# Block-diagonal attention weights: compact transposes, a second buffer, and value products per quadrant in four phases

**Profile.** The page is one execution under the profiler, slowest core; times in us unless marked ns, Lnnn a source line. Parts: engine busy times, 40 slices in busy tenths (PEclk is TensorE's granted clock), DMA queues, the critical chain, the costliest instruction groups (busy, mean ns, idle before and its releaser), DMA issues.

```text
span 1440.6 us, 39287 instructions
## 1 busy us (share of the span) xinstructions
PE 1214.2 (84%) x14456; PEld 1108.5 (77%) x14457; DVE 945.1 (66%) x2400; ACT 429.6 (30%) x733; POOL 582.0 (40%) x694
## 2 busy tenths in 40 slices
PE   5988997979879979989796527999999999999930
PEld 4876886868768868868685427999999999999930
DVE  5998888998888888989878553333333333333336
ACT  3453433423423424333232212222222222222200
POOL 4452544552543455445513231050422513506645
PEclk9999998989989989989898758999999999999965
DMA  5310030030300300301201231121221221214338
GB/s 181 104 50 2 2 123 5 30 97 2 96 30 1 97 30 2 126 2 41 72 2 45 93 133 34 38 96 40 98 99 36 96 96 36 100 37 120 102 96 258
DMA packets 70206, 99.11 MB, mean 69 GB/s; under 512 B 6544, under 2 KB 62496, under 8 KB 68816
## 3 DMA queue, kind: packets, MB, share of 16 engines
q1 hardware_dynamic: 51472, 58.25, 12.6%
q0 software_dynamic: 8256, 29.76, 6.0%
q10 hardware_dynamic: 10368, 9.44, 1.9%
HBM read 60.55 MB, written 36.88 MB: 68 GB/s over the span
## 4 chain that ended last, share of the span: by engine, by line
PE 59%; DVE 27%; issue 7%; POOL 3%; ACT 2%; DMA 1%; DVEq 0%; POOLq 0%; SPq 0%; ACTq 0%
PE pM L1126 11%; PE pA L1113 10%; PE pS L1113 10%; PE pA L909 5%; DVE AT L1246 5%; PE pM L1012 4%; PE pY L976 4%; PE pA L892 4%; PE pY L1137 3%; PE pS L914 2%; DVE den L1271 2%; PE pM L1002 2%; DVE sm L1219 2%; DVE AT L1249 2%; DVE sm L1229 2%
## 5 line engine op out<-in xcount | busy, mean ns | idle before, releaser
L1582 DVE TENSOR_TENSOR YT<-pS,YT 128x704 f32<-128x704 f32 x72 | 64.2, 891 | 199.8 <-ACT YT L834 199.8
L674 ACT ACTIVATE work<-pA 128x512 f32<-128x512 f32 x224 | 131.4, 594 | 206.6 <-PE pA L892 149.8
L892 PE MATMUL pA<-hT_h,big 128*128 128x512 f32 x512 | 170.6, 404 | 5.8 <-ACT work L674 4.0
L1126 PE MATMUL pM<-big,hT_h 128*128 x864 | 160.3, 286 | 6.0 <-issue 4.0
L1113 PE MATMUL pA<-big,hC_h 128*128 x576 | 146.4, 336 | 1.1 <-DVE hC_l L1569 1.1
L1126 PEld LDWEIGHTS pM<-big,hT_h 128*128 128x128 f32 x864 | 134.9, 189 | 11.5 <-issue 9.5
L1113 PE MATMUL pS<-big,hC_h 128*128 x576 | 139.8, 325 | 0.0
L1246 DVE STREAM_TRANSPOSE AT<-sm 32x256 f32<-32x256 f32 x256 | 111.2, 434 | 29.3 <-PE pY L976 23.2
L1126 PE MATMUL pM<-big,hT_l 128*128 x432 | 121.6, 281 | 0.0
L892 PEld LDWEIGHTS pA<-hT_h,big 128*128 128x128 f32 x512 | 96.7, 189 | 31.0 <-ACT work L674 4.8
L1574 DVE TENSOR_TENSOR hT_l<-pY,hT_h 128x768 fp32r<-128x768 f32 x72 | 68.9, 958 | 75.5 <-ACT hT_h L677 75.5
(11 more groups left out here) (213 smaller groups left out, 3066.4 us busy)
## 6 DMA issues: line engine op xcount, KB each, us to landing
expert_rows<-zrow SPq DMA_DIRECT2D x8, 1152.0 KB, 6.7
YT<-dispatched_rows SPq DMA_DIRECT2D x72, 128.0 KB, 2.1
expert_rows<-YT ACTq DMA_DIRECT2D x72, 128.0 KB, 1.7
work<-w POOLq DMA_DIRECT2D x6, 1408.0 KB, 7.3
x_sb<-x SPq DMA_DIRECT2D x8, 512.0 KB, 7.4
xr<-x SPq DMA_DIRECT2D x8, 512.0 KB, 7.6
rows<-mod_rows SPq DMA_DIRECT2D x8, 512.0 KB, 8.8
x_after_attention<-x SPq DMA_DIRECT2D x8, 512.0 KB, 3.1
```

Of the source, the lines that this page charges most:

```text
L674: nc.scalar.activation(dst, src, ACT.Copy).then_inc(s_pe, 1)
L892: last = mm(pA[:, (KD + 7 * g + i) % 2, :], still, moving, start=(k == 0 and m == 0), stop=(k == KD - 1 and m == 2))
L1126: last = mm(pXY[:, 1, 0:D], still, moving, start=(c == 0 and m == 0), stop=(c == FC - 1 and m == 2))
L1582: v.tensor_tensor(hh[:, :, :], p13[1][:, :, 0:FF // 2], gg[:, :, :], ALU.mult).then_inc(s_mu, 1)
```

**Starting point.**

- time, three runs: 1445.8 us median, 1443.08 to 1445.95
- profiled execution: 1442.4 us, span 1440.6 us
- PE busy in the span: 1214.2 us (84%)
- DVE busy in the span: 945.1 us (66%)
- mean granted TensorE clock: 0.924
- chain that ended last, by engine: PE 59%, DVE 27%, issue 7%
- its lines of the transposes: L1246 5%, L1249 2%
- its line of the value products: L976 4%

**Task.**

```python
for lvl, (ql, kl, vl) in enumerate(qkvs):        # lvl n: q, k averaged, v summed over 2**n tokens
    if lvl == 0:
        S = einsum('bnid,bnjd->bnij', ql, kl)    # 16 x 16 blocks, causal inside a block
        A = exp(S - S.max(-1, keepdims=True))
        y = einsum('bnij,bnjd->bnid', A, vl)
    else:                                        # odd block of queries against the even block ahead
        S = einsum('bnid,bnjd->bnij', q2, k1b)
        A = exp(S - S.max(-1, keepdims=True))
        y = repeat(pad(einsum('bnij,bnjd->bnid', A, v1b)), 2 ** lvl, axis=1)
    Ysum += where(keep, y, 0); Asum += where(keep, A.sum(-1), 0)
out = (Ysum / (Asum + EPS)) @ w_out.T + b_out
```

**Modification.** Each head pair's score tiles are transposed by one instruction per level over all 128 partitions, tile by tile in place, into a compact buffer smT with two slots; the wait of the transposes reaches back two steps instead of one. Nothing is spread over block-diagonal matrices, and their clearing at the start is gone. A value product takes the 32 rows of one quadrant of V (32x64 weights) and the 32 columns of one tile (16 in one case), and the columns of the result are chosen by `landing`. There are 96 of them in a step, in four phases. In each phase neighbouring products stand in two quadrants with different output banks; between phases TensorE waits for its own last product of the phase before. The phases are issued one after the other where the 48 products stood.

```diff
@@ -157,8 +157,9 @@
         mx = sb("mx", [P, 2, UNITS * 2])
         rs = sb("rs", [P, UNITS, HEADS])
         rs_done = sb("rs_done", [P, UNITS, HEADS])
-        AT = sb("AT", [P, 2, 5 * 2, P])
-        MG = sb("MG", [P, 2, 2, P + 64])
+        WT = UNITS * 2 * 32
+        smT_all = sb("smT_all", [P, 2 * TT * D])
+        smT = smT_all[:, 0:4 * WT].rearrange("p (s e n) -> p s e n", s=2, e=2)
         YT = sb("YT", [P, 8, SEQ])
         YN_h, YN_l = (sb("YN_" + n, [P, 8, SEQ // 2], F32R) for n in "hl")
         den = sb("den", [HEADS, SEQ])
...
@@ -489,8 +491,6 @@
 
             rstd(0, mv1, rstd1, s_mv1, s_ve1, s_rs1)
             nc.gpsimd.memset(zrow[:, :], 0.0).then_inc(s_b0, 1)
-            nc.gpsimd.memset(AT[:, :, :, :], 0.0).then_inc(s_b0, 1)
-            nc.gpsimd.memset(MG[:, :, :, :], 0.0).then_inc(s_b0, 1)
             nc.gpsimd.memset(rs[:, :, :], 0.0).then_inc(s_b0, 1)
             nc.gpsimd.memset(ones[:, :], 1.0).then_inc(s_b0, 1)
 
...
@@ -954,28 +954,40 @@
                                 last = block(e, u, c, quad, q, k)
                     last.then_inc(s_sc[1], 1)
 
-            def products(b, g):
+            def landing(row, u, quad):
+
+                if u < TT:
+                    return row[:, u * P + quad * 32:u * P + (quad + 1) * 32]
+                level, n = (1, 2 * quad) if u == TT else ((2, 0), (2, 2), (3, 0), (4, 0))[quad]
+                wide = row.rearrange("p (n r s) -> p n r s", r=32, s=1 << level)
+                return wide[:, n:n + 1 if level == 4 else n + 2, 16:32, (1 << level) - 1]
+
+            def products(b, g, phase):
 
                 step = b * GROUPS + g
-                pe.wait_ge(s_at, 24 * step + 24)
-                pe.wait_ge(s_pe, job(b, g, 6) + 1)
-                if some(2 * step):
-                    pe.wait_ge(s_ye, 2 * step)
-                for c in range(2):
-                    for u in range(UNITS):
+                if phase == 0:
+                    pe.wait_ge(s_at, 4 * step + 4)
+                    pe.wait_ge(s_pe, job(b, g, 6) + 1)
+                    if some(2 * step):
+                        pe.wait_ge(s_ye, 2 * step)
+                else:
+                    pe.wait_ge(s_turn, 3 * step + phase)
+                pairs = ((0, 0), (1, 1)), ((1, 0), (0, 1)), ((2, 0), (3, 1)), ((3, 0), (2, 1))
+                for u in range(UNITS):
+                    for quad, c in pairs[phase]:
                         for e in range(2):
-                            val = V[:, g % 2, u, (2 * c + e) * DH:(2 * c + e + 1) * DH]
-                            row = pY[e * DH:(e + 1) * DH, c, :]
-                            if u < TT:
-                                dst, src = row[:, u * P:(u + 1) * P], AT[:, e, 2 * u + c, :]
-                            elif u == TT:
-                                dst = row.rearrange("p (n r s) -> p n r s", r=32, s=2)[:, :, 16:32, 1]
-                                src = AT[:, e, 2 * u + c, :]
-                            else:
-                                dst, src = row.rearrange("p (n s) -> p n s", s=4)[:, :, 3], MG[:, e, c, 0:P]
-                            last = mm(dst, val, src, start=(u == 0), stop=(u == UNITS - 1),
+                            rows_q = slice(quad * 32, (quad + 1) * 32)
+                            n = 16 if (u, quad) == (TT + 1, 3) else 32
+                            at = (2 * u + c) * 32
+                            last = mm(landing(pY[e * DH:(e + 1) * DH, c, :], u, quad),
+                                      V[rows_q, g % 2, u, (2 * c + e) * DH:(2 * c + e + 1) * DH],
+                                      smT[rows_q, g % 2, e, at:at + n],
+                                      start=(phase == 0 and u == 0), stop=(phase == 3 and u == UNITS - 1),
                                       skip_group_check=True)
-                    last.then_inc(s_y, 1)
+                        if phase == 3 and u == UNITS - 1:
+                            last.then_inc(s_y, 1)
+                if phase < 3:
+                    last.then_inc(s_turn, 1)
 
             def sums_transposed(b):
 
...
@@ -1064,11 +1076,13 @@
                         transposed_x(b + 1)
                     if g == 0:
                         if tail(b):
-                            products(b - 1, GROUPS - 1)
+                            for phase in range(4):
+                                products(b - 1, GROUPS - 1, phase)
                         if late(b):
                             count(b - 2)
                     elif head(b):
-                        products(b, g - 1)
+                        for phase in range(4):
+                            products(b, g - 1, phase)
                     if tail(b):
                         if g == 1:
                             broadcast_sums(b - 1)
...
@@ -1237,24 +1251,9 @@
                     dve.wait_ge(s_ex[level], 2 * step + e + 1)
                     tiles = sm[:, e, PIECES[level]].rearrange("p (u c r) -> p u c r", c=2, r=32)
                     v.tensor_reduce(rs[:, units, 4 * g + e:4 * g + e + 3:2], tiles, AX.X, ALU.add).then_inc(s_rs, 1)
-                    if some(2 * step):
-                        dve.wait_ge(s_y, 2 * step)
-                    for quad in range(4):
-                        q = slice(quad * 32, (quad + 1) * 32)
-                        flat = sm[q, e, :].rearrange("p (n r) -> p n r", r=32)
-                        if level == 0:
-                            v.transpose(AT[q, e, 0:2 * TT, quad * 32:(quad + 1) * 32],
-                                        flat[:, 0:2 * TT, :]).then_inc(s_at, 1)
-                            continue
-                        v.transpose(AT[q, e, 2 * TT:, quad * 32:(quad + 1) * 32],
-                                    flat[:, 2 * TT:2 * TT + 2, :]).then_inc(s_at, 1)
-                        if quad < 2:
-                            dst = MG[q, e, :, quad * 64:(quad + 1) * 64].rearrange("p c (n r) -> p c n r", r=32)[:, :, :, 16:32]
-                        elif quad == 2:
-                            dst = MG[q, e, :, 0:P].rearrange("p c (n r s) -> p c n r s", r=32, s=2)[:, :, :, 16:32, 1]
-                        else:
-                            dst = MG[q, e, :, 64:64 + P].rearrange("p c (n r s) -> p c n r s", r=16, s=4)[:, :, :, :, 3]
-                        v.transpose(dst, flat[:, 2 * TT + 2:, :]).then_inc(s_at, 1)
+                    if some(2 * step - 2):
+                        dve.wait_ge(s_y, 2 * step - 2)
+                    v.transpose(smT[:, g % 2, e, PIECES[level]], sm[:, e, PIECES[level]]).then_inc(s_at, 1)
 
             def sums(b):
```

More of the change, by code:

```diff
@@ L233, in build @@
                  + [wout_sb[:, i * TT:(i + 1) * TT, :].rearrange("p t n -> p (t n)") for i in range(2)]
-                 + [AT[:, :, :, :].rearrange("p a b n -> p (a b n)")[:, i * TT * D:(i + 1) * TT * D] for i in range(2)]]
+                 + [smT_all[:, i * TT * D:(i + 1) * TT * D] for i in range(2)]]
         y_high = [work[:, 4 * TT * D:5 * TT * D].rearrange("p (t n) -> p t n", n=D), x_sb[:, :, :]] + [
@@ L276, in build @@
         s_y = sem("s_y")
+        s_turn = sem("s_turn")
         s_ye = sem("s_ye")
@@ L374, in _ @@
                 sp.dma_start(dst, src).then_inc(s_late, 16)
-            sp.wait_ge(s_b0, 6)
+            sp.wait_ge(s_b0, 4)
             sp.dma_start(xs_dram[EXPERTS * CAP:SLOTS, :], zrow[:, :]).then_inc(s_zeros, 16)
@@ L1434, in _ @@
             low_wqkv(1)
-            dve.wait_ge(s_b0, 6)
+            dve.wait_ge(s_b0, 4)
             def keep_sums(b):
```

**After the run.** Run time went up by 2.4%.

The kernel became slower: 1478.96 us median (1475.08 to 1481.8) against 1444.78 us, ratio 1.0236 with a 95% interval of 1.0204 to 1.0267. The forecast was 1375 us. VectorE was relieved as planned, and TensorE lost more than that gave.

The account below looks back on a forecast made before the run. Both engines were taken as nearly full in the attention, with TensorE setting the pace once VectorE is relieved. 1445.8 - 56 (idle time) - 15 (clock), with 0 for small products, gave 1375 us, range 1340 to 1412.

Parts of the forecast that it names:

- VectorE frees 176 us: Attention: four transposes replacing the old ones free 5.5 us of VectorE a step, 176 us in 32 steps.
- The mean per step: Attention transposes on VectorE: two at 0.43 us and two at about 0.3 us, 1.5 us a step.
- TensorE wins back 56 us of idle time: Attention: of TensorE's 12 to 14 us idle a batch, 7 us caused by VectorE goes in each of eight batches.
- Small products cost 0 us net: Attention's value products: 96 small ones plus three waits take 1.9 to 3.7 us a step, in the middle as before.
- the pace of 10 ns a record: Value products priced from 32x32 score tiles at 10 ns each: 96 small products take 1.0 us at best.
- The estimate of 0.3 us a wait: Between the value products' phases: three waits of TensorE for itself add 0.3 us each.
- the 30 us that the prediction allowed: Value products: margin of 30 us either way around their net cost of 0 us.
- The clock rises with less idling, 15 us gained: TensorE's granted clock: less idling lifts it by about 0.02 to 0.03, an estimated 15 us.
- the three terms: Path terms: 56 us less TensorE idle time, 0 us net for small products, 15 us from the clock.
- the draining: Follow-up rival, value products: draining between phases halves the clock; attention clock 0.86 to 0.89, about 1445 us; no chance given.
- VectorE's new pace: Follow-up rival, small products alone: VectorE's old pace keeps attention's clock at 0.92 to 0.95, about 1445 to 1465 us; no chance given.
- The strongest way to the other side: Value products: products and turns take 5 us, TensorE's waits stem from its own order; 1465 us; chance of slower 0.04.

**Why the prediction was wrong.**

The main cause of the slowdown is TensorE's value products in tiles of 32 rows by 64 columns. A step's products, with the waits between their four phases, take longer than the 24 large products, and the clock halves during or right behind them although TensorE is hardly idle. With the compact, double-buffered transposes kept and the large products put back (reading other columns, so that Y has other values), the kernel took 1389.3 us. With the small products it took 1479.0 us, 89.7 us more. Up to the first expert tile 37.3 us of that lie in the value products and 47.9 us in the untouched ones.

- VectorE frees 176 us: right. A transpose over all partitions took 433 ns for 256 columns and 299 ns for 128, as forecast, or 365 ns in the mean, four a step; VectorE's busy time fell from 945.1 to 755.3 us. The mean per step was forecast as 1.5 us and came to 4 x 0.365 = 1.46 us.
- TensorE wins back 56 us of idle time: right in kind, too large. Its idle time up to the first expert tile fell from 144.9 to 104.5 us, 40.4 us. With the new transposes and large products it was 102.0 us, so the new products did not eat it.
- Small products cost 0 us net: wrong, and in part by a misread row. The timeline's 128 records of scores were taken for 128 products; they are 64, two records each. The 96 value products are 192 records, so the pace of 10 ns a record gives 2.0 us at best, not 1.0 us. In fact a step's value products took at least 3.79 us, with the clock full, against 2.77 us. Three waits for TensorE's own last product, put into the large products, made them 0.87 us longer. If they cost the same here, 2.92 us are left for the small tiles themselves, 15.2 ns a record: cutting 128 rows and 128 columns into 32 and 32 saved nothing, while the number of loads grew fourfold. The estimate of 0.3 us a wait was right (0.29 us). Up to the first expert tile the value products took 33.9 us more than before, just over the 30 us that the prediction allowed.
- The clock rises with less idling, 15 us gained: this is the step that failed most. The granted clock from 100 to 760 us fell from 0.93 to 0.88, and the untouched products became 42.4 us longer. The first eight records of the projections of q and k in a step, counted over the 31 steps with value products ahead of them, started more than 300 ns apart in the mean in 14 of them (1 before the change; 246 ns is full speed). With the transposes alone the clock was 0.94, and no step was slow.

Up to the first expert tile the three terms missed by 57 us (clock), 34 us (products) and 16 us (idle time), 107 us in all; TensorE's first product came 3 us earlier, and 104 us lie between the forecast and the measured time.

The clock accounts for the whole loss of the untouched products. Added up from the profile's record of the granted clock, they ran for 173 us at half clock up to the first expert tile, against 77 us with the large products and the same transposes. Work at half clock takes twice its time, so half of the difference is what the clock cost: 48 us. They took 47.9 us longer.

What halves the clock was tested by taking the rivals away. Three such waits among the large products cost 15.7 us and left the q and k products at 401 ns, so the draining is not it. Small products on the old transposes took 1531.9 us with q and k at 438 ns, so VectorE's new pace is not it. The same 96 products of 32 columns with the same waits but over 128 rows brought the clock to 0.98 and q and k to 408 ns, so it is the low tiles: their height, or that two of them run side by side, which this run changed together. The kernel still took 1484.2 us, since its products took 207.7 us instead of 129.0. With the four phases set apart among other work it took 1458.9 us, 20.1 us less than back to back, at a clock of 0.92.

One more rival is settled by the trace. The small products also wait for their own issue, 15.5 us in the whole kernel:

```profile
L982 PE MATMUL pY<-smT_all,work 32*64 32x32 f32 (+1 forms) x6144 | 131.2, 228 | 24.4 <-issue 15.5
```

But in 13 of the 32 steps TensorE was idle for less than 0.3 us among them, and in 12 of these the clock fell within 6 us of their start all the same. Over all steps it did so in 31 of 32, against 4 before the change, 2 with the new transposes and large products, and 2 with the tall tiles.

The Trainium skill ("TensorE: Matmul & The Clock Gate", Part 1) says that the clock has two states and follows how busy the array has lately been. The trace agrees on the states, 0.64 us for three output-projection products behind the small tiles at a granted clock of 0.50, and 0.36 us once it was 1.00 again. It shows besides that the clock also falls when TensorE is issued low tiles with only 0.28 us of idle time in 3.8 us.

Whether the waits between the phases are needed was not tested. The Trainium skill ("TensorEngine Tiling (Array Packing)", Gotcha 1: PSUM Pressure) says that different row tiles can't access the same PSUM bank at once and that the program has to see to it. No run here shows such a collision, and a kernel without the waits wasn't tried.

The strongest way to the other side was told as 5 us instead of 2.8 us for products and turns, ending at 1465 us. The median step took 4.64 us, near it. It left the clock of the other products out, the larger part.

What stays open: whether the height of the tiles or their running side by side lowers the clock, and how much of the clock's loss a better spreading would give back. With the phases apart, two of them and the pooled scores still stand directly ahead of q and k, which stayed at 434 ns.

**What to carry to other kernels.**

Cutting a product into 32-row tiles saved no time here, where the number of loads grew fourfold; price such a cut by the time per record of the nearest rows, and count how many records one product leaves first. Look at the clock of the products behind a stretch of low tiles too, as their loss can be larger than the tiles' own. Where a change has a producer's half and a consumer's half, try each alone: here the transposes alone were worth 54.6 us, and the products cost 88.0 us.

**What the runs showed of the hardware.**

- Behind a stretch of 32x64 tiles TensorE's clock halved with hardly any idle time: 3.79 us of them with 0.28 us idle, then 3.4 us at a granted clock of 0.50. With the same stream in tiles of 128 rows the clock was 0.98 between 100 and 760 us, higher than the 0.93 of the kernel before.
- Two quadrants side by side do run at once. Less the 0.87 us of waits, 192 records take 3.79 - 0.87 = 2.92 us in low tiles and 6.48 - 0.87 = 5.61 us in tall ones, a factor of 1.9. The Trainium skill ("TensorE: Matmul & The Clock Gate", Part 3) tells of such gains of concurrent tiles, and the trace agrees.
- A wait of TensorE for its own last product costs 0.29 us in a stream of large products.
- A VectorE transpose over 128 partitions costs no more than one over 32 with as many columns: 128x256 took 433 ns after the change, one quadrant's 32x256 took 434 ns before it.

```profile
L1256 DVE STREAM_TRANSPOSE smT_all<-sm 128x256 f32<-128x256 f32 x37 | 16.0, 433 | 0.0
L1256 DVE STREAM_TRANSPOSE smT_all<-sm 128x128 f32<-128x128 f32 x38 | 11.4, 299 | 0.0
```
